# The router's layer norm, turns and two-part split of three groups of tokens, moved into the output stage

### What is the reference?

```python
    # end of the second attention: O are its rows, W its gate
    mu = O.mean(axis=-1, keepdims=True)
    var = O.var(axis=-1, keepdims=True)
    Y = (O - mu) / jnp.sqrt(var + GN_EPS) * gn_gamma + gn_beta
    return W * Y @ wo_w
...
    # second feed-forward part, on xt = layernorm(x + attention)
    sh_mid = gelu(jnp.einsum('th,ehd->ted', xt, Wsh_up))        # two shared experts of 256
    shared_out = jnp.einsum('ted,edh->th', sh_mid, Wsh_down)
    probs = jax.nn.softmax(xt @ W_router, axis=-1)              # 16 routed experts
    top_v, top_i = jax.lax.top_k(probs, 2)
    ...
    return shared_out + routed_out                              # added to x
```

### Which lines change?

The router's norm, turns and split are made in the output stage for groups 0 to 2; group 3 stays in the router stage. The results `xnt` lie where `queries` and `ogate` lay, so a group's part is written only after the output stage has read that group. The normalizing of rows, of both norms in both stages, goes from VectorE to ScalarE (`ScalarNorm`); GpSimd makes two more small operations for each group's norm (minus the mean, and its product with `rstd`). The shared weights are loaded in the output stage. In the router stage the logits of groups 0 to 2 come first, then group 3's turns, then the shared experts with the plan spread between them; the `lo` parts of the router's and the up weights go from GpSimd to VectorE.

```diff
+class ScalarNorm(Norm):
+    def on_pool(self, pool, n):
...
+        pool.tensor_scalar(self.vareps[:, :], self.meanvar[:, :, 1], self.eps, None, ALU.add).then_inc(self.vareps_ready, 1)
+        pool.tensor_scalar(self.minus_mean[:, :], self.meanvar[:, :, 0], -1.0, None, ALU.mult).then_inc(self.vareps_ready, 1)
+        pool.wait_ge(self.vareps_ready, 2 * n + 2)
+        pool.tensor_tensor(self.rstd[:, :], self.vareps[:, :], self.minus_half[:, :], ALU.pow).then_inc(self.rstd_ready, 1)
+        pool.wait_ge(self.rstd_ready, n + 1)
+        pool.tensor_tensor(self.offset[:, :], self.minus_mean[:, :], self.rstd[:, :], ALU.mult).then_inc(self.offset_ready, 1)
+    def rows_on_scalar(self, act, n, i, row, out):
+        act.wait_ge(self.offset_ready, n + 1)
+        act.activation(out, row, ACT.Identity, scale=self.rstd[:, i:i + 1], bias=self.offset[:, i:i + 1]
+                       ).then_inc(self.normed, 1)
...
 def output_stage(nc, kept, io):
...
     # ScalarE, after the split of w_out
+            normed_y(0)
             for g in range(NG):
+                if g + 1 < NG:
+                    normed_y(g + 1)
                 gated(g, g % 2)
+                if g >= 2:
+                    turned_x(g - 2)
+                if g >= 1:
+                    normed_x(g - 1)
+            turned_x(NG - 2)
...
     # VectorE
-            norms(0)
-            norms_and_gated(0, 0)
-            for g in range(1, NG):
-                norms_and_gated(g, g % 2)
-                rows(g - 1)
+            y_stats(0)
+            for g in range(NG):
+                if g + 1 < NG:
+                    y_stats(g + 1)
+                gated(g, g % 2)
+                if g >= 2:
+                    turned_x(g - 2)
+                if g >= 1:
+                    rows(g - 1)
+                    x_stats(g - 1)
+            turned_x(NG - 2)
             rows(NG - 1)
...
     # TensorE
+            def x_turns(g):
+                for i in range(GT):
+                    pe.wait_ge(next_norm.normed, g * GT + i + 1)
+                    pe.wait_ge(y_read, min(g + 2, NG - 1) * KD + i + 1)
+                    wait_count(pe, x_lo, (g - 1) * GT + i + 1)
...
             turns(0)
-            for g in range(NG):
-                if g + 1 < NG:
-                    turns(g + 1)
-                rows(g)
+            turns(1)
+            rows(0, range(GT))
+            turns(2)
+            rows(1, range(GT))
+            x_turns(0)
+            rows(2, (0, 1))
+            turns(3)
+            rows(2, (2, 3))
+            x_turns(1)
+            rows(3, (0, 1))
+            x_turns(2)
+            rows(3, (2, 3))
...
 def router_stage(nc, kept, io):
...
     # TensorE
-            staggered(ahead, logits_part, shared_part)
-            up_part(NG - 2)
+            pe.wait_ge(split.lo_ready, 1)
+            pe.wait_ge(set_dve, 2)
+            logits_part(0)
+            logits_part(1)
+            turn_logits(0)
+            logits_part(2)
+            turn_logits(1)
+            x_turns()
+            turn_logits(2)
+            up_part(0, (0, 1))
+            logits_part(3)
+            up_part(0, (2,))
+            turn_logits(3)
+            up_part(0, (3,))
+            down_part(0)
+            up_part(1, (0, 1))
...
-            down_part(NG - 2)
-            shared_part(NG - 1)
+            up_part(1, (2, 3))
+            down_part(1)
+            up_part(2)
+            down_part(2)
+            up_part(3, (0, 1))
             pe.wait_ge(ids_hot, 2)
...
+            up_part(3, (2, 3))
+            down_part(3)
```

More of the change, by code:

```diff
@@ L932, in on_pool, with on_vector @@
             pool.tensor_tensor(lo, self.raw_part(n), whole(hi), ALU.subtract).then_inc(self.lo_ready, 1)
+    def on_vector(self, dve, parts):
+        for n in parts:
+            _, hi, lo, _ = self.parts[n]
+            dve.wait_ge(self.hi_ready, n + 1)
+            dve.tensor_tensor(lo, self.raw_part(n), whole(hi), ALU.subtract).then_inc(self.lo_ready, 1)
 class Norm:
@@ L1372, in _, with load_shared @@
             head(KD - 1, False)
+def load_shared(eng, kept, io):
+    first, rest = kept.shared_loaded
+    eng.dma_start(kept.shared_raw[:, 0, 0:KD * E1].rearrange("p (k e) -> p k e", k=KD),
+                  io["w_router"].rearrange("(k p) e -> p k e", p=P)).then_inc(first, 16)
+    for k in range(KD):
+        eng.dma_start(kept.shared_raw[:, 1 + k, :], io["wsh_up"][k * P:(k + 1) * P, :]).then_inc(rest, 16)
+    for j in range(2 * HID // P):
+        eng.dma_start(kept.shared_raw[:, 1 + KD + j, :], io["wsh_down"][j * P:(j + 1) * P, :]).then_inc(rest, 16)
 def output_stage(nc, kept, io):
@@ L1382, in output_stage @@
         split = Split(mem, "out_w", [(io["wo"][k * P:(k + 1) * P, :], w_out[0][:, k], w_out[1][:, k], D) for k in range(KD)])
-        norm = Norm(mem, "out_norm", GN_EPS, kept.passed)
+        norm = ScalarNorm(mem, "out_norm", GN_EPS, kept.passed)
+        next_norm = ScalarNorm(mem, "route_norm", LN_EPS, kept.passed)
         gamma_beta = sb("gamma_beta", [P, 2, KD])
@@ L1393, in output_stage, with by_chunk @@
         row_filled, row_added = sem("row4_filled"), sem("row4_added")
+        x_turned, x_hi, x_lo = sem("x4_turned"), sem("x4_hi"), sem("x4_lo")
+        row_stored = [sem(f"row4_stored{i}") for i in range(GT)]
         block = ctx.enter_context(nc.Block())
         def out_row(g, i):
-            return kept.queries[:, :, bass.ds(g * GW + i * P, P)]
+            return kept.queries[:, :, g * GW + i * P:g * GW + (i + 1) * P]
+        def by_chunk(ap):
+            return ap.rearrange("p (c t) -> p c t", c=KD)
         @block.gpsimd
@@ L1402, in _ @@
             norm.pool_start(pool)
+            next_norm.pool_start(pool)
             norm.on_pool(pool, 0)
+            norm.on_pool(pool, 1)
             split.on_pool(pool, range(len(split.parts)))
-            norm.on_pool(pool, 1)
-            with pool.Fori(2, NG) as g:
-                norm.on_pool(pool, g)
+            norm.on_pool(pool, 2)
+            next_norm.on_pool(pool, 0)
+            norm.on_pool(pool, 3)
+            next_norm.on_pool(pool, 1)
+            next_norm.on_pool(pool, 2)
         @block.sync
@@ L1411, in _ @@
             split.load(sp)
+            load_shared(sp, kept, io)
+            rows = kept.xn_dram.rearrange("(n p) d -> p n d", p=P)
+            for g in range(NG - 1):
+                for i in range(GT):
+                    sp.wait_ge(next_norm.normed, g * GT + i + 1)
+                    sp.dma_start(rows[:, g * GT + i, :], xn[:, i, :]).then_inc(row_stored[i], 16)
+            for i in range(GT):
+                sp.wait_ge(row_stored[i], 16 * (NG - 1))
         @block.scalar
@@ L1417, in _, with normed_y, normed_x, turned_x @@
             act.wait_ge(small_loaded, 16)
+            def normed_y(g):
+                wait_count(act, turned, g * KD)
+                for i in range(GT):
+                    norm.rows_on_scalar(act, g, i, out_row(g, i), yn[:, i, :].rearrange("p (h d) -> p h d", h=KD))
+            def normed_x(g):
+                for i in range(GT):
+                    wait_count(act, x_turned, (g - 1) * GT + i + 1)
+                    wait_count(act, row_stored[i], 16 * g)
+                    next_norm.rows_on_scalar(act, g, i, kept.x[:, g * GT + i, :], xn[:, i, :])
+            def turned_x(g):
+                for i in range(GT):
+                    act.wait_ge(x_turned, g * GT + i + 1)
+                    act.activation(kept.xnt[0][:, :, g * GW + i * P:g * GW + (i + 1) * P], by_chunk(turn_bank[i][:, :]),
+                                   ACT.Copy).then_inc(x_hi, 1)
             def scaled(g, c):
@@ L1460, in lo_part, with gated @@
                 dve.tensor_tensor(zp[slot][1][:, c], z[:, c % 2], whole(zp[slot][0][:, c]), ALU.subtract).then_inc(z_lo, 1)
-            def norms_and_gated(g, slot):
-                if g + 1 < NG:
-                    norms(g + 1, meanwhile=lambda: gate(g, 0))
-                else:
-                    gate(g, 0)
+            def gated(g, slot):
+                gate(g, 0)
                 for c in range(1, KD):
@@ L1471, in norms_and_gated, with turned_x @@
                 lo_part(g, slot, KD - 1)
+            def turned_x(g):
+                for i in range(GT):
+                    part = slice(g * GW + i * P, g * GW + (i + 1) * P)
+                    dve.wait_ge(x_hi, g * GT + i + 1)
+                    dve.wait_ge(z_ready, g * KD + KD)
+                    dve.tensor_tensor(kept.xnt[1][:, :, part], by_chunk(turn_bank[i][:, :]), whole(kept.xnt[0][:, :, part]),
+                                      ALU.subtract).then_inc(x_lo, 1)
             def rows(g):
@@ L1495, in turns, with rows @@
                     done.then_inc(turned, 1)
-            def rows(g):
+            def x_turns(g):
+                for i in range(GT):
+                    pe.wait_ge(next_norm.normed, g * GT + i + 1)
+                    pe.wait_ge(y_read, min(g + 2, NG - 1) * KD + i + 1)
```

(156 more changed lines are left out.)

94 lines of the change are left out of this document (51 added, 43 removed).

### What did one profiled run look like?

The page is one execution under the profiler, slowest core; times in us unless marked ns, Lnnn a source line. Parts: engine busy times, 40 slices in busy tenths (PEclk is TensorE's granted clock), DMA queues, the critical chain, the costliest instruction groups (busy, mean ns, idle before and its releaser), DMA issues. The chain is left out here.

```text
span 1202.1 us, 14554 instructions
## 1 busy us (share of the span) xinstructions
PE 943.6 (78%) x4164; PEld 733.5 (61%) x4165; DVE 721.4 (60%) x1219; ACT 480.5 (40%) x869; POOL 387.2 (32%) x321
## 2 busy tenths in 40 slices
PE   1256867889999999966896986957999699999910
PEld 1245655667777777754775775845777466776700
DVE  5878888367777777756434766957248233333335
ACT  3434514257777777762334544423232011111100
POOL 4422100047877777753000003023000122222155
PEclk9968868889999999986997997977999899999965
DMA  6110000022211221211001101032000696344368
GB/s 220 53 35 35 1 1 1 5 97 97 97 69 75 96 96 49 95 35 61 1 0 62 70 1 35 1 106 105 1 1 1 244 387 230 126 127 131 109 188 257
DMA packets 37255, 102.16 MB, mean 85 GB/s; under 512 B 5136, under 2 KB 6160, under 8 KB 34640
## 3 DMA queue, kind: packets, MB, share of 16 engines
q1 hardware_dynamic: 21152, 64.63, 14.6%
q0 software_dynamic: 6320, 20.71, 6.1%
q10 hardware_dynamic: 9744, 16.34, 3.8%
HBM read 80.82 MB, written 20.84 MB: 85 GB/s over the span
## 5 line engine op out<-in xcount | busy, mean ns | idle before, releaser
L762 POOL TENSOR_TENSOR expert_hid<-expert_prod,expert_gates 128x512 f32<-128x512 f32 x128 | 212.5, 1665 | 72.8 <-DVE expert_prod L829 71.7
L829 DVE TENSOR_TENSOR expert_prod<-up,expert_relu 128x512 f32<-128x512 f32 x128 | 88.3, 690 | 70.9 <-ACT expert_relu L791 70.9
L1963 POOL DMA_INDIRECT slot_rows<-xn_scratch,slot_token x47 | 44.5, 947 | 252.3 <-PE turn L2056 144.5
L2020 DVE COPY slot_y<-y 128x512 f32<-128x512 f32 x47 | 32.5, 692 | 132.1 <-PE y L2078 132.1
L786 ACT ACTIVATE expert_relu<-gate 128x512 f32<-128x512 f32 x128 | 76.8, 600 | 68.5 <-PE gate L61 68.5
L820 DVE TENSOR_TENSOR expert_hidp_lo<-expert_hid,expert_hidp_hi 128x512 fp32r<-128x512 f32 x128 | 96.1, 751 | 0.1
L2070 PE MATMUL up<-w_rt_up,slot_xt 128*128 x376 | 90.2, 383 | 0.0
L2078 PE MATMUL y<-w_rt_down,slot_mid_t 128*128 x188 | 88.4, 593 | 0.6 <-ACT slot_mid_t L1988 0.6
L779 ACT ACTIVATE expert_hidp_hi<-expert_hid 128x512 fp32r<-128x512 f32 x128 | 80.0, 625 | 4.0 <-POOL expert_hid L762 1.9
L791 ACT ACTIVATE expert_relu<-expert_relu 128x512 f32<-128x512 f32 x128 | 79.5, 621 | 0.1
L2070 PEld LDWEIGHTS up<-w_rt_up,slot_xt 128*128 128x128 f32 x376 | 68.8, 193 | 7.7
(11 more groups left out here) (324 smaller groups left out, 2504.8 us busy)
## 6 DMA issues: line engine op xcount, KB each, us to landing
expert_gates<-gate_scratch SPq DMA_DIRECT2D x16, 1024.0 KB, 5.4
y_scratch<-slot_y ACTq DMA_DIRECT2D x47, 256.0 KB, 2.0
w_rt_up<-in_wrt_up SPq DMA_DIRECT2D x16, 512.0 KB, 5.4
w_rt_down<-in_wrt_down SPq DMA_DIRECT2D x16, 512.0 KB, 7.4
expert_raw<-in_experts SPq DMA_DIRECT2D x16, 384.0 KB, 3.1
x_rows<-in_x SPq DMA_DIRECT2D x4, 1024.0 KB, 5.4
ctx_t<-in_ctx_t SPq DMA_DIRECT2D x4, 1024.0 KB, 5.0
ctx_raw<-in_ctx_t SPq DMA_DIRECT2D x4, 1024.0 KB, 4.8
```

The source lines that it names most:

```text
L762: pool.tensor_tensor(hid[:, m % 4], prod[:, m % 2], gates[:, i, g * GW:(g + 1) * GW], ALU.mult).then_inc(hid_ready, 1)
L829: dve.tensor_tensor(prod[:, m % 2], up_bank[m % 2][:, :], relu2[:, m % 2], ALU.mult).then_inc(prod_ready, 1)
```

### What were the times without the change?

| what | before |
|---|---|
| median of 3 runs | 1204.7 us (1200.56 to 1206.06) |
| profiled execution: its time / its span | 1203.85 us / 1202.1 us |
| TensorE busy, of the span | 943.6 us (78%) |
| VectorE busy | 721.4 us (60%) |
| ScalarE busy | 480.5 us (40%) |
| GpSimd busy | 387.2 us (32%) |
| output stage: VectorE's first statistics to its last addition | 727.41 to 794.93 us |
| first `row` matmul of the output stage | 744.66 us |
| router stage: VectorE's first statistics to its last instruction | 795.24 to 940.02 us |
| first `up` matmul of the router stage | 834.69 us |

### What did the forecast say?

The router's front was taken as latency-bound and its rest as TensorE-bound, the changed output stage as bound by a chain through three engines. 32 us added less 26 removed gave 6 us slower, 1211 us; range 1198 to 1221.

### Faster or slower?

The kernel needs nearly the same time, 0.39% more.

The changed kernel takes 1209.7 us (median of 14 runs, 1205.4 to 1213.8) against 1204.7 us before (14 runs, 1199.7 to 1210.8). The ratio is 1.0039, 95% interval 1.0022 to 1.0055: slower by about 5 us, which is 0.4% and clear of the noise. The profiled execution of the changed kernel has a span of 1208.2 us.

What follows compares the result with a forecast made beforehand.

Steps and rivals of the forecast that it cites:

- The two stages' lengths add, since no other work runs beside them: Output and router stages: they run in a row, so their length changes add to the time directly, 6 us slower in sum.
- The output stage was put at 32 us more: Output stage: 100 us where 68 were, because each group runs through three engines in order.
- the router was put at 26 us less: Router stage: from 145 us to about 119, by a shorter front; the rest stays bound by TensorE.
- a front of some 20 us: Router before `up`: weight split about 4.5 us, three groups' logits about 10, one group's turns and split about 6; before, 39.
- a chain of VectorE, GpSimd, ScalarE and again VectorE: Output stage: one group's statistics, factors, rows, gated chunks, `lo` parts, additions and next statistics follow in order, 20 to 23 us.
- The gated chunks of a group: Output stage chain: gated chunks at 1.4 us each, about 7 us a group.
- GpSimd's factors: Output stage chain: GpSimd's step, 1.25 us before, takes some 2.5 us with two more operations.
- ScalarE's four rows: Output stage chain: ScalarE's four normalized rows of a group take 2.4 us.
- TensorE's turns were to wait for the chain: Output stage: TensorE's turns wait in gaps of 5 to 7 us, after which TensorE starts at the lower clock level.
- The first group was put 4 us later: Output stage's start: the first group starts 4 us later, since ScalarE splits `w_out` first.
- the last turns and half of the last product hang behind the third group's norm: Output stage's end: the last turns and half of the last rows come behind the third group's norm; no separate size given.
- The way to the other side: Output stage: engines overlap better than the chain, growth only 16 us, time 1195 us; chance of faster 0.27.

### Why was the prediction right?

Main cause: the change makes the output stage 28.5 us longer (67.5 to 96.0 us) and the router stage 22.7 us shorter (144.8 to 122.1 us), and the kernel 5.0 us slower. The output stage grew chiefly by waits that the order of the engines' lists makes. With the same work in another order (its own norm two groups ahead, the router's norm one group later) the stage took 77.2 us, 18.8 us less, and the kernel 1191.8 us, faster than before. At most 9.7 us of the growth are the work itself. (A group's rows go through the stage as four chunks, which ScalarE scales and VectorE gates and splits.)

- "The two stages' lengths add, since no other work runs beside them": right. The stages' differences sum to 5.8 us, the medians differ by 5.0 us.
- The sum came out closer than its terms. The output stage was put at 32 us more and grew by 28.5; the router was put at 26 us less and lost 22.7. Both are too large by a little over 3 us and cancel in the difference, so that 1211 us forecast against 1209.7 us measured is in part luck.
- The router was put 26 us shorter, by a front of some 20 us before the first `up` matmul in place of 39. It became 22.7 us shorter. The front was right: 20.8 us (820.34 to 841.18). The rest was 2 us longer than supposed, which nothing here splits up: TensorE still waited 2.0 us for row additions and 1.5 us for the `lo` part of gelu's results, and the first `up` matmuls ran at the lower clock after its 3.7 us wait (0.63 us a matmul until 844.7 us, 0.39 us from 845.1 us on).
- The output stage was put 32 us longer by a chain of VectorE, GpSimd, ScalarE and again VectorE that each group goes through alone, 20 to 23 us a group. It grew by 28.5 us, and the chunks of groups 1, 2 and 3 start 14.0, 19.4 and 19.1 us after those of the group before (740.16, 754.13, 773.48, 792.55). Of the 28.5 us, 16.7 lie there, between the first and the last group's chunks (52.4 us, before 35.7), 5.6 ahead of the first chunk and 6.2 behind the last group's first. The chain is shown by the two orders that loosen it: the stage took 87.5 us with its own norm two groups ahead, and 77.2 us with the router's norm one group later too, where the 52.4 us are 32.6.
- Its terms were off both ways. The gated chunks of a group take 5.6 us, not about 7. GpSimd's factors take 1.9 us (748.49 to 750.40), not 2.5: the two added operations cost 0.2 us each. ScalarE's four rows take 2.9 us, not 2.4, at 0.80 us each where a copy takes 0.60. The Trainium skill, ScalarE: Activation LUTs, "What ACT_TABLE_LOAD costs", gives 280 ns + 0.833 ns per element for a bias read from a per-partition operand and 93 ns for a second such operand. For 512 elements that is an estimate of 0.80 us, and the trace agrees.
- TensorE's turns were to wait for the chain in gaps of 5 to 7 us, each with a start at the lower clock. Behind the first product the gaps are smaller, and most are not the turns': the products of groups 1, 2 and 3 wait 2.2, 4.8 and 2.5 us for their banks (the accumulators in which their rows form), which VectorE's additions of the group before free. The turns behind them wait 2.9 us in sum for ScalarE's chunks and 1.7 us for normalized rows. The granted clock fell to 0.50 behind the 4.8 us wait (782 to 787 us) and behind the 1.7 us one (811 to 814 us), and stayed at 1.00 behind the other two. TensorE's same 304 instructions were busy for 69.0 us here and for 62.9 us in the order that took 77.2 us, so the lower clock cost some 6 us.
- The first group was put 4 us later, since ScalarE splits `w_out` first. The first product begins 20.3 us after the first statistics, where it was 17.3: 3.0 us later. Besides the split, ScalarE normalizes the second group's rows (736.54 to 739.47 us) ahead of the first chunk.
- One step was not borne out: that the last turns and half of the last product hang behind the third group's norm. TensorE waited 1.7 us there, and with the whole product ahead of the turns the stage stayed at 95.7 us, since VectorE's last split and additions then come behind the turns. What holds the start of the last product is the banks: VectorE's additions that free them come behind the split of the router's turned rows.
- The prediction did not separate the two parts of the cost. With only the output stage's norm put on ScalarE, and the router as before, the stage took 79.9 us and the kernel 1215.4 us: 12.4 us of the 28.5 come from that part, and by difference 16.1 us from the router's work. Before, VectorE filled part of GpSimd's delay with a gated chunk and made the rows itself; in the new order it waits through GpSimd's and ScalarE's steps.
- The way to the other side was named as a better overlap, with a stage that grows by 16 us and a time of 1195 us. The changed kernel does not have it, but the reordered one does: 9.7 us of growth, 1191.8 us.

### What carries over to other kernels?

When work is moved into an earlier stage to fill its idle engines, follow one group through the lists of all engines: here VectorE was busy for 60% of the stage and ScalarE for 50%, and still they took turns, so that the stage grew by 28.5 us where another order of the same work grew it by 9.7. Moving a step from one engine to another in a chain cost little here by its duration (four tiles' rows took 2.9 us on ScalarE, 1.9 us on VectorE) and much by the point in the other engine's list at which it stands; make the statistics and factors of a later group before the long work of this one, and put the added work's steps behind the chunks that the slowest engine needs next. A wait that repeats with nearly the same length from group to group (here 5.6 to 5.9 us in three of four) is the sign of it.

### What did the runs show of the hardware?

VectorE's normalizing of four tiles took 1.92 us when GpSimd was idle, but 5.71 us when GpSimd ran its weight subtractions at the same time. In the kernel before, VectorE in the router stage, ahead of and beside them:

```profile
799.47 1.92 DVE L973 TENSOR_SCALAR xn<-x_rows,route_norm_meanvar,route_norm_rstd 128x512 f32<-128x512 f32 x4 [1.48 <-POOL route_norm_rstd L959]
...
809.01 5.71 DVE L973 TENSOR_SCALAR xn<-x_rows,route_norm_meanvar,route_norm_rstd 128x512 f32<-128x512 f32 x4 [1.47 <-POOL route_norm_rstd L959]
```

and GpSimd at the second of them:

```profile
808.95 5.48 POOL L932 TENSOR_TENSOR w_shup_lo<-shared_w_raw,w_shup_hi 128x512 fp32r<-128x512 f32 x4
```

The same happened at 821.45 us (5.72 us, beside GpSimd's 5.50 us for the down weights), so twice 3.8 us of the router's old front were this, and the change took them away with the row work. The Trainium skill, SBUF — State Buffer, "Terms", says that VectorE and GpSimd contend for one pair of ports, which one instruction holds until it ends. The traces agree with it, but no run here tried the two apart.
